# Row maxima of an attention layer fed in at other places of the instruction order

## The edit

Feeds are added between keys and values of the second chunk (four pieces) and of the third (two), and two more among the last chunk's up products. Among the downs of chunk c = 2 there are five feeds for eight, among those of c = 3 seven for eight; the last of these take from the second tile's list when the first is empty. Behind the last chunk, three places that fed one piece feed two, and one place that fed none feeds two. The list of pieces is the same.

```diff
@@ keys_values
                 values(c, (j,))
+            if c == 1 or hold and j < KC:
+                feed(early, 1, "max0")
             if upcoming and j == 1:
@@ up products
             if c >= 2:
                 feed(early, 1, "max0m")
+            if last and i in (3, 7):
+                feed(early, 1, "max0m")
@@ moe and down tiles
-            if c >= 2:
-                feed(early, 1, "max0")
+            if last or c == 2 and j < KC:
+                feed(early or late, 1, "max0" if early else "max1")
             add(("down0", v))
...
             add(("root2", v))
-            if c >= 2:
-                feed(early, 1, "max0")
+            if last and j != 1 or c == 2 and j != 2:
+                feed(early or late, 1, "max0" if early else "max1")
@@ behind the last chunk
     feed(late, 1, "max1")
     add(("turn", "b", end, 1))
     score(2)
-    feed(late, 1, "max1")
+    feed(late, 2, "max1")
     for w in range(KC):
         add(("k", end, w))
         score(2)
+        feed(late, 2, "max1")
     add(("k2", end, 0))
     add(("k2", end, 1))
     add(("stack", end))
     for j in range(TC):
         values(end, (j,))
         score(1)
-        feed(late, 1, "max1")
+        feed(late, 2, "max1")
     while late:
         score(1)
         feed(late, 1, "max1")
```

## The computation

```python
def ffn(h):                       # S=2048 rows, HID=256, INTER=1024, 8 experts, top 2
    routing, _ = top_k(h @ gate_w, 2)
    shared = square(relu(h @ up_w)) @ down_w
    y = shared + (h @ expert_w) * routing.sum(-1, keepdims=True)
    return layernorm(y) * ln_gamma + ln_beta

def attn(x):                      # 16 heads of 16
    Q, K, V = split(x @ Wq.T), split(x @ Wk.T), split(x @ Wv.T)
    scores = causal(Q @ K.T / sqrt(16))
    return merge(softmax(scores) @ V) @ Wo.T

x = x + 0.5 * ffn(layernorm(x))
x = x + attn(layernorm(x))
x = x + 0.5 * ffn(layernorm(x))
```

## The kernel as it stood

| | before |
|---|---|
| time, median of 3 runs | 282.33 us (281.05 to 282.56) |
| profiled execution, its own time | 280.86 us |
| its span on the slowest core | 279.1 us |
| TensorE matmul busy | 259.3 us, 93% |
| VectorE busy | 178.2 us, 64% |
| ScalarE busy | 131.7 us, 47% |
| GpSimd busy | 43.2 us, 15% |
| chain that ended last: TensorE, VectorE, DMA queue | 66%, 13%, 6% |

### One profiled run, no edit

One profiled execution on the slowest core, in us unless ns is written; L12 is line 12 of the kernel. 1 busy time (PEld: TensorE's weight loads), 2 busy tenths in 40 slices (PEclk: granted clock), 3 DMA queues, 4 the chain that ended last, 5 costly groups with the idle time before them and its releaser, 6 DMA issues.

```text
span 279.1 us, 6017 instructions; the slowest of 8 cores (276.1 to 279.1 us)
## 1 busy us (share of the span) xinstructions
PE 259.3 (93%) x2292; PEld 199.7 (72%) x2292; DVE 178.2 (64%) x514; ACT 131.7 (47%) x295; POOL 43.2 (15%) x110
## 2 busy tenths in 40 slices
PE   7999999999989999999799989899999999879893
PEld 7988887879876788866488868675556454447782
DVE  0445579534767566887458996448977889952223
ACT  2377145962325762216751045564557554347520
POOL 5001200016000052000044531031111101120100
PEclk9999999999999999999999999999999999999998
DMA  5999111398860227700019820439200000000001
GB/s 119 349 215 190 71 33 46 93 195 193 133 113 1 75 71 145 127 0 2 0 29 205 153 40 2 115 115 186 43 4 2 2 2 2 0 4 4 2 0 38
DMA packets 15820, 21.76 MB, mean 78 GB/s; under 512 B 3056, under 2 KB 14064, under 8 KB 15408
## 3 DMA queue, kind: packets, MB, share of 16 engines
q1 hardware_dynamic: 15792, 21.38, 35.0%
HBM read 15.48 MB, written 3.80 MB: 69 GB/s over the span
## 4 chain that ended last, share of the span: by engine, by line
PE 66%; DVE 13%; SPq 6%; issue 5%; DMA 5%; ACT 4%; POOL 0%; DVEq 0%; ACTq 0%; POOLq 0%
PE ps L1176 23%; PE ps L1250 18%; PE ps L1364 7%; PE ps L1318 6%; DMA mask<-in_need_row 5%; PE ps L1348 5%; DVE ps L982 3%; PE ps L1308 2%; PE ps L1168 1%; SPq L616 1%; PE ps L1344 1%; DVE stat L1043 1%; DVE y L1041 1%; DVE yh L1049 1%; ACT relu L823 1%
## 5 line engine op out<-in xcount | busy, mean ns | idle before, releaser
L1250 PE MATMUL ps<-wd,hT 128*128 128x256 f32 x256 | 58.1, 380 | 0.0
L1176 PE MATMUL ps<-xT,wall 128*128 128x512 f32 x192 | 51.8, 415 | 0.7 <-DVE mxp L982 0.6
L1250 PEld LDWEIGHTS ps<-wd,hT 128*128 128x128 f32 x256 | 48.0, 190 | 6.2
L982 DVE CUSTOM_DVE_ANT_0 ps<-ps,mask 128x512 f32<-128x512 f32 x64 | 43.5, 702 | 2.8 <-PE ps L1318 2.6
L1176 PEld LDWEIGHTS ps<-xT,wall 128*128 128x128 f32 x192 | 35.9, 189 | 8.6 <-DVE mxp L982 0.9
L895 ACT ACTIVATE pr<-ps 128x512 f32<-128x512 f32 (+3 forms) x64 | 28.2, 498 | 19.9 <-PE ps L1348 19.6
L1318 PE MATMUL ps<-K,Q 128*128 128x512 bf16 (+1 forms) x64 | 24.7, 388 | 2.6 <-DVE mxp L982 0.9
L1348 PE MATMUL ps<-Q,K 128*128 128x128 bf16 (+6 forms) x384 | 26.2, 206 | 0.0
L1086 DVE TENSOR_REDUCE mxp<-ps 128x1 f32<-128x512 f32 x32 | 21.6, 689 | 6.8 <-PE ps L1318 6.3
L1176 PE MATMUL ps<-wall,xT 128*128 128x264 f32 (+1 forms) x132 | 24.7, 324 | 0.8 <-ACT moe L833 0.5
L1348 PEld LDWEIGHTS ps<-Q,K 128*128 128x128 bf16 x384 | 22.0, 98 | 4.4
(11 more groups left out here) (124 smaller groups left out, 379.1 us busy)
## 6 DMA issues: line engine op xcount, KB each, us to landing
k_parts_d<-parts SPq DMA_DIRECT2D x8, 384.0 KB, 3.1
K<-k_parts_d SPq DMA_DIRECT2D x4, 768.0 KB, 9.0
raw_x<-in_xT SPq DMA_DIRECT2D x8, 256.0 KB, 6.4
K<-ones SPq DMA_DIRECT2D x4, 512.0 KB, 5.9
K<-k_parts_d SPq DMA_DIRECT2D x4, 512.0 KB, 11.6
raw_u<-in_up_w SPq DMA_DIRECT2D x4, 256.0 KB, 6.4
wd<-in_down_w SPq DMA_DIRECT2D x1, 1024.0 KB, 8.6
x<-in_x SPq DMA_DIRECT2D x2, 512.0 KB, 8.0
```

The lines of the kernel that those rows point to most:

```text
L982: return nc.vector.tensor_tensor_reduce(scores, scores, mask[:, first:first + w], 1.0, LOWEST, ALU.add, ALU.max, dst)
L1176: mm = nc.tensor.matmul(dst, lhs(a, k), rhs(b, k), start=(n == 0), stop=(n == 3 * len(chunks) - 1))
L1250: mm = nc.tensor.matmul(ps[:, bank_of(ring), 0:D], hid[:, i, P * j:P * j + P], wd[:, i, :], start=(i == 0), stop=(i == IC - 1))
```

## A guess before measuring

It took VectorE as the fuller engine in the tail and TensorE as full among keys and values. Terms -3.7 +3.0 -1.0 +0.5 -0.3 gave -1.5 us, 280.8 us, range 278.4 to 283.2 us.

## Timing with the edit

Slower: a run takes 2.8% more time than it did.

The change makes the kernel slower: 290.08 us (median) for 281.69 us, a ratio of 1.0282 with a 95% interval of 1.0222 to 1.0343, so about 7.9 us.

What follows compares the result with a forecast made beforehand.

Steps and rivals of the forecast that it cites:

- the term of 0.5 us: Middle steps and last chunk's up products: ten masked maxima for unmasked ones and two more maxima load VectorE, plus 0.5 us.
- The later turn of the last chunk's rows: Last chunk: pieces added among the up products delay its turn; part of the 284.5 us case, slower 0.16.
- Ten maxima moved into the last chunk's values and keys: Among keys and values, 175 to 190 us: each of ten maxima adds likely 0.3 us of TensorE time, plus 3.0 us.
- its strongest way to slower: Maxima share two PSUM banks with keys, TensorE waits 0.5 us behind six pairs; last chunk's turn late: 284.5 us, slower 0.16.
- The tail, ten steps without a maximum: Score steps behind the last keys and values: ten lose their maximum, from 0.97 to 0.6 us each, minus 3.7 us.
- The wait for GpSimd's parts: First tile's maxima finish before the last chunk ends, so TensorE no longer waits 1.2 us for GpSimd: minus 1.0 us.
- Chunk two, minus 0.3 us: In chunk two, downs lose three pieces of maxima and keys gain four: minus 0.3 us.

## Review

### Why the prediction was wrong

It forecast 280.8 us, 1.5 us faster; the kernel took 290.08 us for 281.69, ratio 1.0282.

**The main cause** is in the last chunk's up products and the q product behind them, where the prediction saw no more than a part of 0.5 us. TensorE waited there for VectorE, and its granted clock then fell to half. There the change added two maxima, and with them the turned maxima of the second group came to stand between the last up product and the q product. On the median of the cores the stretch from the end of chunk two to the first down product of chunk three grew from 24.8 to 30.6 us, 5.8 of the 6.3 us lost at the end. The traces and runs show this:

- The q product and the turned maxima share PSUM bank 0. TensorE waited 1.41 us for VectorE to copy them out, behind two more maxima, and the 24 products of q and the third chunk's keys then took 7.51 us for 4.33 on the slowest core, its granted clock at 0.50, 1.2 GHz. All 8 cores show such a drop there, to between 0.50 and 0.79 in a window of 5 us, none of them before the change. With q in a bank of its own and no piece moved, the stretch was 27.6 us and the kernel took 286.14 us, ratio 1.0147. With only the turned maxima put two pieces later it took 286.27 us, ratio 1.0161.
- The added maxima wait for VectorE: the second of a pair needs one of two banks, and TensorE stood 1.84 us behind the fourth up product, where VectorE was at the four normalized tiles. The turn of the normalized rows after that came 2.1 us later than before (134.69 for 132.54 us).
- With both undone, the two maxima out and the turned ones one piece later, the end came 3.8 us earlier than in the changed kernel (155.3 for 159.1 us after chunk two), and the stretch was 26.0 us. Taking out the two maxima alone gave back only 1.1 us at the end, 288.48 us: it moved the turned maxima right behind the turn of the rows in the same bank, a wait of 3.36 us.
- Side by side, the runs split the 5.8 us like this, as an estimate: 3.0 for the shared bank and the clock (30.6 less 27.6), of which the wait is 1.4 (one core whose clock fell to 0.50 in both kernels went from 32.2 to 30.7 us); 1.6 for the two maxima among the up products and the places of the turned ones (27.6 less 26.0); 1.2 for the maxima moved between the third chunk's keys (26.0 less 24.8). These last were not taken out by themselves.

The step that failed is thus the term of 0.5 us for "two more among the last chunk's up products load VectorE", which it shares with ten masked maxima of the middle steps. It counted their work. It didn't follow the order of the list to see what now stood next to what, though a count of pieces to the next mturn would have shown it; and it took the full clock of the page before as given. The maxima between the third chunk's keys have no term in the sum at all. The later turn of the last chunk's rows was named as a way to slower, but not the bank or the clock.

**Ten maxima moved into the last chunk's values and keys, plus 3.0 us.** Too small, and by the order nine go there, the tenth into chunk three: the stretch from the fifth score step, the first behind the first tile's maxima, to the end of the last values grew from 18.5 to 24.4 us (168.28 to 186.75 before, 174.09 to 198.45 after), 0.65 us a piece for 0.3. VectorE has the time, but the keys go through the same two banks, so product, split and maximum ran one after the other; the key products lay 3.97 us apart for 2.57 when only these pairs were added to the kernel before. This is the mechanism that the prediction named first in its strongest way to slower; it counted six pairs at 0.5 us, where the order has seven, and put that case at 284.5 us in all.

**The tail, ten steps without a maximum, minus 3.7 us.** This came true. From the last values to the end of the score steps the kernel took 64.9 us for 68.7, minus 3.8 us, and steps without maxima took 0.55 us. Pairs and tail together: with only the pairs added to the kernel before, it needed 2.4 us more to the end of the last tile (284.97 us, ratio 1.0083); with only them taken out of the changed kernel the time stayed (289.60 us, ratio 1.0270), and on cores with the same clock the part behind chunk three was 1.1 us shorter. Why the pairs cost less in the changed kernel than in the old one was not settled.

**The wait for GpSimd's parts, minus 1.0 us.** It did go, from 1.2 to 0.2 us. The first turn of the normalized rows came 1.7 us sooner after chunk three (7.9 us for 9.6, from the last y to the split of the turned rows). Then the second turn waited 0.9 us for a maximum, a wait that the kernel before doesn't have, and of the 1.7 us only 0.6 was left (10.8 us for 11.4). The fifth score step thus began 1.7 us sooner after chunk three, and behind chunk three the account closes: minus 1.7, plus 5.9, minus 3.8, 0.4 us in all of the 6.3.

**Chunk two, minus 0.3 us.** No gain is to be seen: from the last y of chunk one to that of chunk two the median of the cores is 39.8 us for 39.6, and the cores of one kernel differ by 1.0 us.

On the granted clock: on the slowest core TensorE was busy 2.66 us of the 5 us in which the drop began, between waits of 0.51, 1.10 and 1.41 us. The Trainium skill (TensorE: Matmul & The Clock Gate, section "A second HAM failure mode: psum-queue depth-cycling") describes that short idle spells between groups of products that cycle through PSUM banks can make the clock swing between its two levels. This trace agrees: the longest wait in the stretch was 1.84 us, and the clock was at 0.50 in 145 to 150 us, back at 0.96 in 150 to 155 us. What sets it off on one core and not on another is open: with q in its own bank six cores kept the clock and two lost it, at the same order of work, and with the turned maxima two pieces later all eight kept it.

### What to carry to other kernels

When pieces of work are fed into a list that is kept in order, write the new order down around each shared PSUM bank: a turn or copy that is triggered by a count of pieces moves when pieces are added elsewhere, and can land between two users of its bank. An engine with idle time doesn't make a piece free if the piece must pass through the same two banks as the work beside it; the price is the round of product, copy and release, not the busy time. Taking a piece out moves such a turn as well: here it opened a wait of 3.36 us, and only 1.1 us came back. So check the neighbours after every edit, and first give one of two users that meet in a bank another one: that alone took back half of the loss here.

### What the runs showed of the hardware

- A row of waits of 0.5 to 1.8 us each was enough for the granted clock to fall to 0.50, and the fall cost 3.2 us: in the kernel with q in its own bank, cores with the same order of work needed 27.58 us without it and 30.75 us with it for the same stretch. Waits of 0.46, 1.31 and 0.68 us in the same place of the kernel before left it at 1.00 on all eight cores.
- Cores that keep the clock can repeat each other closely: counted from the end of chunk two, six cores of that kernel agree within 0.1 us over 156 us. A drop can come elsewhere too: before the change two cores needed 0.8 and 1.0 us more than the lowest, with the granted clock at 0.88 and 0.86 in 240 to 250 us, and in the kernel with only the pairs one core needed 158.4 us for 155.2, with the clock at 0.85 in 200 to 210 us. The end of chunk two itself lies 3 us apart between cores (118.7 to 121.6 us before the change), so marks counted from a common event tell more than the span of the slowest core.
